# One tanh over both token halves for w, LayerNorm put on by ScalarE, and a new order of the steps

### What does this kernel compute?

```python
xn = _layernorm(x, axis=-1)                     # (x - mean) / sqrt(var + eps), over 256 channels
delta = shifted - x                             # x is xn here; shifted: one token earlier
xp = jnp.tanh((x + delta * mu0) @ W_x0.T)       # 5 ranks of 32
mus = jnp.einsum('blnr,hnr->blnh', xp, W_x2.reshape(HID, 5, R)) + x_bias
r = (x + delta * mu_r) @ W_r.T
w = jnp.tanh((x + delta * mu_w) @ W_w1.T) @ W_w2.T + b_w2     # 256 -> 64 -> 128
k = (x + delta * mu_k) @ W_k.T
v = (x + delta * mu_v) @ W_v.T
g = (x + delta * mu_g) @ W_g.T
o = _rwkv6_scan(r, k, v, -exp(w), bonus)        # then group norm, * silu(g), @ W_o.T
h = gelu(xn @ bw1.T + b1)                       # 256 -> 1024
out = x + o * silu(h @ bw2.T + b2)              # 1024 -> 256
```

### What was edited?

- w's rank product is made once for each half of the tokens: the first 256 tokens' 64 ranks stand in partitions 0 to 63, the other 256 tokens' in 64 to 127. One tanh of 128x256 in float32 takes the place of two of 128x512, and VectorE's split into high part and rest (`split_w`) is gone. The second product is one float32 matmul for each half, with a weight that is zero in the other half's partitions.
- LayerNorm is put on by ScalarE as `x * rstd + offset`, with `offset = -mean * rstd` from a small step of VectorE, where VectorE did `(x - mean) * rstd`.
- The lists of all engines have a new order, in the first rows, in the body and in the last rows. The body now begins and ends at another place of the row's work. The cut diff shows the new operations and a part of the lists.

```diff
+            def ln_apply(n, p, _):                          # ScalarE
+                act.wait_ge(offset_ready, n)
+                for c in range(C):
+                    last = act.activation(xt[:, c, :], xt[:, c, :], ACT.Identity,
+                                          bias=offset[:, c:c + 1], scale=rstd[:, c:c + 1])
+                last.then_inc(xn_ready, 1)
...
             def w_tanh(n, p, _):                            # ScalarE
                 act.wait_ge(w1_psum, n)
                 wait(act, w2_psum, p)
-                act.activation(wst[:, :], front_ps[:, 0:T], ACT.Tanh).then_inc(wsth_ready, 1)
-                wait(act, wst_ready, p)
-                act.activation(wt[:, :], front_ps[:, 0:T], ACT.Tanh).then_inc(wt_ready, 1)
+                act.activation(wt[:, :], front_ps[:, 0:HT], ACT.Tanh).then_inc(wt_ready, 1)
...
-            def ln_apply(n, p, _):                          # VectorE
+            def ln_offset(n, p, _):
                 dve.wait_ge(ln_rstd, n)
-                for c in range(C):
-                    last = dve.tensor_scalar(xt[:, c, :], xt[:, c, :], meanvar[:, c, 0:1],
-                                             rstd[:, c:c + 1], ALU.subtract, ALU.mult)
-                last.then_inc(xn_ready, 1)
+                wait(dve, xn_ready, p)
+                dve.scalar_tensor_tensor(offset[:, :], meanvar[:, :, 0], -1.0, rstd[:, :], ALU.mult, ALU.mult)\
+                    .then_inc(offset_ready, 1)
...
-            def split_w(n, p, _):                           # VectorE
-
-                dve.wait_ge(wt_ready, n)
-                dve.wait_ge(wsth_ready, n)
-                dve.tensor_tensor(wst[GLR:P, :], wt[GLR:P, :], wst[GLR:P, :], ALU.subtract)\
-                    .then_inc(wst_ready, 1)
...
-            def split_ww2(n, p, _):                         # VectorE, once
+            def place_ww2(n, p, _):
                 dve.wait_ge(mix_loaded, 16 * len(mix_loads))
-                dve.tensor_copy(ww2_h[:, :], ww2_f[:, :]).then_inc(ww2_high, 1)
-                dve.wait_ge(ww2_high, 1)
-                dve.tensor_tensor(ww2_l[:, :], ww2_f[:, :], ww2_h[:, :], ALU.subtract).then_inc(ww2_ready, 1)
+                dve.wait_ge(zeros_ready, 1)
+                for b in range(2):
+                    last = dve.tensor_copy(ww2_z[b * GLR:(b + 1) * GLR, b, :], ww2_f[b * GLR:(b + 1) * GLR, :])
+                last.then_inc(ww2_ready, 1)
...
             def w_rank(n, p, _):                            # TensorE
...
-                project(front_ps[:, 0:T], ww1_s, 0).then_inc(w1_psum, 1)
+                for a in range(HB):
+                    for b in range(2):
+                        last = mm(front_ps[b * GLR:(b + 1) * GLR, 0:HT],
+                                  [(ww1_s[:, a, 0:GLR], yy[:, 0, a * T + b * HT:a * T + (b + 1) * HT])],
+                                  start=a == 0, stop=a == HB - 1)
+                last.then_inc(w1_psum, 1)
 
             def w_proj(n, p, _):
                 once(pe, ww2_ready, n)
                 pe.wait_ge(yt_ready, NMU * p + 3)
-                pe.wait_ge(wst_ready, n)
-                mm(front_ps[:, 0:T], [(ww2_h[:, :], wst[:, :]), (ww2_l[:, :], wst[:, :])])\
-                    .then_inc(w2_psum, 1)
+                pe.wait_ge(wt_ready, n)
+                for b in range(2):
+                    last = mm(front_ps[:, b * HT:(b + 1) * HT], [(ww2_z[:, b, :], wt[:, :])])
+                last.then_inc(w2_psum, 1)
...
             def body(A, F, K):                              # TensorE, the part from w's rank product on
...
                 do(w_rank, A)
                 do(level, F, 2)
-                do(ffn2, A, 1)
                 do(mus, A, 2)
+                do(ffn2, A, 2)
+                do(ffn1, A, 5)
+                do(w_proj, A)
                 do(level, F, 3)
-                do(ffn2, A, 2)
                 do(r_proj, A)
-                do(w_proj, A)
-                do(ffn1, A, 5)
-                do(ffn1, A, 6)
                 do(level, F, 4)
-                do(mus, A, 3)
-                do(ffn2, A, 3)
-                do(ffn2, A, 4)
...
```

More of the change, by code:

```diff
@@ L114, in rwkv6_gated_ffn @@
         rstd = sb("rstd", [P, C], F32)
+        offset = sb("offset", [P, C], F32)
         minus_half = sb("minus_half", [P, CH], F32)
@@ L206, in rwkv6_gated_ffn @@
         ln_rstd = sem("ln_rstd")
+        offset_ready = sem("offset_ready")
         xn_ready = sem("xn_ready")
@@ L373, in first @@
             def first():
+                do(load_residual, ROW0)
                 do(load_x, ROW1)
                 do(stack, ROW0)
-                do(load_residual, ROW0)
+                do(stack, ROW1)
                 do(load_x, ROW2)
-                do(stack, ROW1)
+                do(store, ROW0)
                 do(stack, ROW2)
-                do(store, ROW0)
             def body(A, F, K):
@@ L558, in first @@
             def first():
+                do(ln_apply, ROW0)
+                do(sign_in, ROW0)
                 do(x_out, ROW0)
-                do(sign_in, ROW0)
                 do(abs_in, ROW0)
@@ L571, in first @@
                 do(gelu, ROW0, 3)
+                do(gelu, ROW0, 4)
                 do(w_tanh, ROW0)
-                do(gelu, ROW0, 4)
+                do(gelu, ROW0, 5)
                 do(decay, ROW0)
                 do(r_out, ROW0)
-                do(gelu, ROW0, 5)
                 do(gelu, ROW0, 6)
@@ L579, in first @@
                 do(gelu, ROW0, 7)
+                do(ln_apply, ROW1)
                 do(expand, ROW0, 0)
@@ L582, in first @@
                 do(x_out, ROW1)
+                do(x_high, ROW1)
                 do(expand, ROW0, 1)
-                do(x_high, ROW1)
                 do(g_tanh, ROW0)
@@ L605, in first @@
                 do(kt_out, ROW0)
+                do(ln_apply, ROW2)
                 do(gelu, ROW1, 6)
                 do(gelu, ROW1, 7)
+                do(o_square, ROW0, 0)
+                do(v_out, ROW1)
                 do(o_square, ROW0, 1)
-                do(v_out, ROW1)
-                do(o_square, ROW0, 0)
                 do(x_high, ROW2)
@@ L613, in first @@
                 do(expand, ROW1, 0)
-                do(o_affine, ROW0, 1)
                 do(g_tanh, ROW1)
                 do(o_affine, ROW0, 0)
+                do(o_affine, ROW0, 1)
+                do(expand, ROW1, 1)
+                do(y0_high, ROW2)
                 do(gelu, ROW2, 0)
-                do(y0_high, ROW2)
                 do(z_out, ROW1)
-                do(expand, ROW1, 1)
                 do(xpw_tanhs, ROW2)
+                do(gelu, ROW2, 1)
                 do(xp_tanhs, ROW2)
-                do(gelu, ROW2, 1)
+                do(z_tanh, ROW1)
                 do(gelu, ROW2, 2)
                 do(expand, ROW1, 2)
-                do(z_tanh, ROW1)
                 do(gelu, ROW2, 3)
@@ L631, in first @@
                 do(gelu, ROW2, 4)
+                do(decay, ROW2)
                 do(r_out, ROW2)
-                do(decay, ROW2)
                 do(expand, ROW1, 5)
[L635 to L638, removed]
             def body(A, F, K):
+                do(gelu, F, 5)
+                do(k_out, F)
+                do(kt_out, K)
+                do(gelu, F, 6)
                 do(gelu, F, 7)
+                do(ln_apply, A)
                 do(o_square, K, 0)
@@ L660, in body @@
                 do(expand, F, 2)
+                do(gelu, A, 3)
                 do(expand, F, 3)
@@ L663, in body @@
                 do(expand, F, 4)
-                do(gelu, A, 3)
                 do(gelu, A, 4)
+                do(decay, A)
                 do(r_out, A)
-                do(decay, A)
                 do(expand, F, 5)
[L669 to L672, removed]
             def last():
+                do(gelu, ROWZ, 5)
+                do(k_out, ROWZ)
+                do(kt_out, ROWY)
+                do(o_square, ROWY, 0)
+                do(v_out, ROWZ)
                 do(o_square, ROWY, 1)
-                do(v_out, ROWZ)
-                do(o_square, ROWY, 0)
+                do(o_affine, ROWY, 0)
+                do(o_affine, ROWY, 1)
                 do(expand, ROWZ, 0)
-                do(o_affine, ROWY, 1)
-                do(o_affine, ROWY, 0)
                 do(expand, ROWZ, 1)
-                do(gelu, ROWZ, 7)
+                do(gelu, ROWZ, 6)
                 do(expand, ROWZ, 2)
-                do(g_tanh, ROWZ)
                 do(expand, ROWZ, 3)
                 do(expand, ROWZ, 4)
+                do(g_tanh, ROWZ)
                 do(expand, ROWZ, 5)
                 do(kt_out, ROWZ)
+                do(gelu, ROWZ, 7)
+                do(o_square, ROWZ, 0)
+                do(o_square, ROWZ, 1)
                 do(z_out, ROWZ)
                 do(z_tanh, ROWZ)
-                do(o_square, ROWZ, 0)
-                do(o_square, ROWZ, 1)
                 do(o_affine, ROWZ, 0)
@@ L701, in _ @@
             pool.memset(Sx[:, :, :, :], 0.0)
```

(235 more changed lines are left out.)

35 lines of the change are left out of this document (14 added, 21 removed).

### What did one profiled run look like?

How to read it: one execution, slowest core, us unless ns; L and a number is a source line. 1 busy time by engine, 2 the same in 40 slices (tenths; PEclk the granted TensorE clock), 3 DMA queues, 4 the chain that set the end, 5 groups by cost and what they waited for, 6 DMA issues and landing times. The chain is left out here.

```text
span 863.3 us, 23466 instructions
## 1 busy us (share of the span) xinstructions
PE 783.5 (91%) x8512; PEld 432.6 (50%) x8512; DVE 704.6 (82%) x1237; ACT 639.8 (74%) x1046; POOL 536.5 (62%) x392
## 2 busy tenths in 40 slices
PE   1889898999999999999999999999999999999755
PEld 1344544546464554646455454646455464645433
DVE  5878878888888988878898888889888888887543
ACT  5688586796868789686868869686887968686441
POOL 1559548385775848477575847657584856756321
PEclk9999999999999999999999999999999999999857
DMA  9200002030200203030020203011020302001100
GB/s 327 79 25 26 2 21 79 2 99 0 85 13 20 77 4 93 0 97 0 24 73 9 88 0 97 0 54 43 14 84 0 97 0 78 19 18 55 47 4 25
DMA packets 41115, 40.60 MB, mean 47 GB/s; under 512 B 6400, under 2 KB 39936, under 8 KB 40576
## 3 DMA queue, kind: packets, MB, share of 16 engines
q1 hardware_dynamic: 40512, 36.05, 13.8%
q10 hardware_dynamic: 576, 4.19, 1.2%
HBM read 23.45 MB, written 8.39 MB: 37 GB/s over the span
## 5 line engine op out<-in xcount | busy, mean ns | idle before, releaser
L722 POOL TENSOR_TENSOR hl<-hf,hh 128x512 f16<-128x512 f32 x128 | 170.9, 1339 | 116.4 <-ACT hf L426 116.3
L443 ACT ACTIVATE Rx<-RK 32x256 f32<-32x256 f32 x384 | 160.7, 418 | 23.8 <-DVE RK L1029 16.1
L733 POOL TENSOR_TENSOR yy<-yt,xnT 128x1024 f32<-128x1024 f32 x80 | 160.3, 2004 | 5.3 <-DVE yt L946 5.3
L946 DVE SCALAR_TENSOR_TENSOR yt<-front_ps,xb_s,delta 128x512 f32<-128x512 f32 x160 | 111.8, 739 | 21.3 <-PE front_ps L1350 21.2
L426 ACT ACTIVATE hh<-hid_ps,b_s,alpha 128x512 f16<-128x512 f32 x128 | 99.3, 776 | 32.3 <-PE ffn_ps L1350 27.9
L763 POOL TENSOR_TENSOR rs<-ss,minus_half 128x8 f32<-128x8 f32 x32 | 56.2, 1772 | 90.0 <-DVE ss L1060 90.0
L1016 DVE COPY_PREDICATED PT<-masks_s,back_ps 128x512 f32<-128x512 uint8 x96 | 87.4, 910 | 28.8 <-PE back_ps L1350 27.4
L1350 PE MATMUL hid_ps<-xh,sign 128*128 128x512 f16 x256 | 97.8, 382 | 9.4 <-POOL xl L756 8.6
L426 ACT ACTIVATE hf<-hid_ps,b_s,alpha 128x512 f32<-128x512 f32 x128 | 99.2, 775 | 0.0
L1350 PE MATMUL ffn_ps<-hh,sign 128*128 128x512 f16 x256 | 98.2, 384 | 0.0
L1350 PE MATMUL ffn_ps<-hl,sign 128*128 128x512 f16 x256 | 97.9, 382 | 0.0
(11 more groups left out here) (122 smaller groups left out, 1567.9 us busy)
## 6 DMA issues: line engine op xcount, KB each, us to landing
xt<-in_x SPq DMA_DIRECT2D x16, 512.0 KB, 4.1
xres<-in_x SPq DMA_DIRECT2D x16, 512.0 KB, 3.8
out_y<-xres SPq DMA_DIRECT2D x16, 512.0 KB, 3.1
xps<-xph SPq DMA_DIRECT2D x128, 32.0 KB, 1.8
xps<-xpl SPq DMA_DIRECT2D x128, 32.0 KB, 1.8
Rx<-in_w_cols ACTq DMA_DIRECT2D x1, 1024.0 KB, 7.1
w_stage<-in_w_rows ACTq DMA_DIRECT2D x1, 1024.0 KB, 9.7
yy<-in_w_cols ACTq DMA_DIRECT2D x1, 1024.0 KB, 11.9
```

The lines of the kernel that those rows point to most:

```text
L443: last = act.activation(dst, src, ACT.Copy)
L722: pool.tensor_tensor(hl[:, m % 2, :], hf[:, m % 2, :], hh[:, m % 2, :], ALU.subtract)\
L733: pool.tensor_tensor(yy[:, o % 2, :].rearrange("p (a t) -> p a t", a=HB), yt[:, o % 2, :].rearrange("p (a t) -> p a t", a=HB), xnT[:, :, 1 ...
L946: last = dve.scalar_tensor_tensor(yt[:, o % 2, a * T:(a + 1) * T], front_ps[:, a * T:(a + 1) * T], xb_s[:, a, k:k + 1], delta[:, a, :], AL ...
```

### How long did it take before?

| | |
|---|---|
| time, median of 3 runs | 862.83 us (861.32 to 863.18) |
| the profiled execution's own time | 865.13 us |
| its span | 863.3 us |
| granted TensorE clock, mean | 0.978 of full speed |
| TensorE (PE) busy | 783.5 us (91%) |
| VectorE (DVE) busy | 704.6 us (82%) |
| ScalarE (ACT) busy | 639.8 us (74%) |
| GpSimd (POOL) busy | 536.5 us (62%) |

### Faster or slower?

Run time went down by 1.4%.

The changed kernel takes 851.78 us (median of 4 runs, 850.88 to 852.39) against 863.0 us of the kernel before (861.32 to 863.85): ratio 0.986, 95% interval 0.9841 to 0.988. The profiled execution's span is 849.1 us against 863.3.

What follows compares the result with a forecast made beforehand. The prediction took TensorE to set the pace: about -8 us from its work over 16 rows, some -4 us from its idle time, start and tail about zero, giving 851 us, between 841 and 862.

Steps and rivals of the forecast that it cites:

- the rank product's saving: w's rank product on TensorE: the two token halves overlap, about 0.95 us a row in place of 1.96, 1.0 us less.
- sign of overlap: Evidence for overlapping halves: 64x32 products on different column halves take 16 ns each, where 64 columns twice cost about 50.
- a step is worth what it takes from TensorE: Steady state: TensorE, busy 96.60 of 100 us, sets the pace; added is what a step closes of its 3.4% standing.
- what had been counted for it: w's second product: four float32 passes of 0.23 us replace two float16 ones, 0.9 us in place of 0.45.
- the forecast 0.5: Net saving of TensorE work from both of w's products: about 0.5 us a row, 8 us over 16 rows.
- shrinks by over a microsecond: The wait for the rank product's tanh, claimed to get shorter by more than a microsecond.
- what was given to the waits: TensorE's 1.7 us idle per row: shorter tanh wait and earlier VectorE answers close 0.2 to 0.3, some 4 us.
- ScalarE's cost: ScalarE gains four passes, loses one and a half tanh: about +0.8 us a row, staying near 81%, behind TensorE.
- Start and tail: First and last rows: chains across engines, reordered in both directions, left at about zero.
- The other side, 869 us: Rival: halves don't overlap, rank product 1.8 us, and ScalarE's extra passes delay gelus; near 869 us, chance of slower 0.16.

### Why was the prediction right on the time, and where its reasons failed?

851 us was forecast, 851.78 measured. The sum was right, and so was its size by the row (some 0.75 us forecast, 0.79 measured), but its terms were partly right for other reasons. That they added up is partly luck.

- Main cause. A row, one of 16, takes 48.90 us in place of 49.69. w's new path (the rank product in two halves, one tanh, a float32 second product) and the new order of the steps pay only together: with both, and LayerNorm left on VectorE, the kernel took 856.35 us and a row 49.19; with w's path alone 861.15 us and with the order alone 864.22 us, with rows of 49.72 and 49.66, against some 863 us before. LayerNorm on ScalarE brought the other 4.6 us, 0.29 us a row, on top of these two: alone it took 863.93 us, and with w's path in the old order 861.90 us. With the new order and w's old path it was not run.
- The size of the rank product's saving was right, the mechanism wrong. The prediction let the two token halves overlap because they write different columns, 0.95 us a row in place of 1.96. It measured 1.08 us, but with the products of one half made before those of the other it stayed 1.09 us and 850.58 us in all. In that run a 64-column float32 product of 256 tokens ends every 0.22 us, where a 128-column one takes 0.45 us, and neighbours on the same columns were as quick as neighbours on different ones. The prediction's sign of overlap, 16 ns for each 64x32 product, fits narrow products that are cheap by themselves as well. The Trainium skill (TensorEngine Tiling (Array Packing), Overview) gives up to twofold where a dimension of the product is at most 64; 1.08 against 1.96 us agrees. It puts this down to an array split into independent tiles; no run here shows which tiles the instructions used, and whether the two instructions of one product overlap stays open.
- The step that does not hold is "a step is worth what it takes from TensorE". It was read from an average, 96.60 busy of 100 us. With w's path in the old order, TensorE's busy time fell by 0.48 us a row, its idle time grew by 0.51, and the row stayed as it was. Of the 0.87 us that the rank product got shorter, 0.41 became a wait for VectorE's select, the step that reads what the scan's level before wrote; the second product took back 0.43, about what had been counted for it. A busy engine whose every step waits for another engine soon after is not yet the limit.
- In the new order w's path was worth 0.47 us a row, close to the forecast 0.5, and this is luck: the gain is not that of the products. From the rank product on, its own stretch got 0.26 us shorter (0.55 us again went to the select) and the second product 0.29 us longer. What remains is 0.43 us at the next product into the rank product's bank, which waits until tanh has read that bank. One tanh of 0.38 us stands there in place of two of 0.60, and TensorE's wait fell from 0.60 to 0.18 us. The prediction named that wait ("shrinks by over a microsecond") and gave it, with VectorE's earlier answers, 0.2 to 0.3 us a row as a side gain. In the kernel before TensorE did not wait there at all; the new order opens this wait, and the short tanh closes most of it.
- LayerNorm's move was worth 0.29 us a row, within what was given to the waits, and through a chain that the prediction didn't have: VectorE reaches the group norm's sum of the row before 0.89 us earlier, GpSimd comes 0.29 us earlier to `xl`, the low part of the normalised row, and TensorE's first `ffn1` of the next row, which reads it, waits 0.36 in place of 0.65 us.
- By the shares of 310 to 710 us the whole change took 0.70 us a row from TensorE's busy time, forecast 0.5, and 0.09 from its idle time, forecast 0.2 to 0.3. This split is rough: the new order alone, with the same products, already shows 0.20 us less of busy time.
- ScalarE's cost was mis-sized and had no effect. Four passes of 0.59 us less 0.81 us of tanh are +1.55 us a row, not +0.8. They stand in a stretch of 4.44 us in which ScalarE waited for TensorE.
- Start and tail were left at zero. In the profiled spans the stretch before the fifth row is 5.0 us shorter and the tail 0.5 us, but single executions of the kernel before lie up to 5.5 us apart (859.98 to 865.44 us), and the changed kernel with the halves one after the other, its lists the same, reached the fifth row 2.3 us later than the changed kernel. The second to the fourth row take 104.5 us before, 101.7 with w's path alone, 101.4 with the order alone and 98.6 with the whole change; but the second row is reached 1.7 us later than before with the whole change. Which steps do this was not isolated.
- The other side, 869 us, supposed a rank product of 1.8 us, with halves that don't overlap. With the halves one after the other it took 1.09 us, so this price does not exist in this kernel.

### What carries over to other kernels?

When an engine is 97% busy, follow its stretch past the step that gets shorter to the next point where it waits for another engine; what arrives there earlier is the gain, the rest becomes idle time. A static order hides the waits of the operations that it was made for, so a new operation and a new order should be tried together: here w's path and the order each left the row as it was, and both together shortened it by 1%. And an off-path engine's queue position can matter more than its load: one short reduction that VectorE started 0.89 us earlier was worth 0.29 us a row, while the same step taken off VectorE in the old order was worth nothing.

### What did the runs show of the hardware that was not expected?

- A float32 product with 64 columns of weights costs half of one with 128: 0.22 against 0.45 us for 256 tokens, also when its neighbours use the same columns.
- On ScalarE the passes that read scale and bias per partition are dearer than those of the same size without: for 512 elements 0.78 us (gelu) against 0.59 us (tanh), with 0.69 us for the exponential that reads a bias alone (`ew`); for 256 elements 0.59 us (`xt`) against 0.38 us (`wt`). That is some 0.2 us a pass. The passes differ in function too, and `xt` is read from SBUF, so the operands as the cause are likely but not isolated.
- VectorE's `delta`, a difference of two tensors in SBUF, took 2.48 us before, while GpSimd's `xl` ran beside it, and 1.23 us after, where the new order has put it ahead of `xl`, beside GpSimd's two powers of 128x8. The Trainium skill (GPSIMD Engine Reference, Specifications) has the two engines share their way to SBUF when VectorE reads two inputs there; the trace agrees for `xl`. It brought nothing by itself: with the new order alone `delta` took 1.22 us, and the row was 49.66 us.
